# A message product moved between the two halves of an activation, and projection stores moved to GpSimd's queue, in a graph attention layer on one core

## The chip, the cores and the metric

One Trainium2 chip, one core of it. The metric is the device time of the kernel in microseconds (us), the median of several executions. PE is TensorE (its weight loads are listed apart as PEld), DVE is VectorE, ACT is ScalarE, POOL is GpSimd and SP is SyncE, which here only issues DMAs.

## What is computed

A graph attention layer over 12,500 nodes of 256 numbers and 200,000 edges sorted by receiver, 8 heads of 32, all in float32, then a residual sum and a layer norm:

```python
sent = jnp.einsum('ed,dhk->ehk', nodes[senders], Wi) + bi
recv = jnp.einsum('ed,dhk->ehk', nodes[receivers], Wj) + bj
x = mish(sent + recv)
logits = jnp.einsum('ehk,k->eh', x, a_w) + a_b
maxs = jax.ops.segment_max(logits, receivers, num_segments=n)
unnorm = jnp.exp(logits - maxs[receivers])
denom = jax.ops.segment_sum(unnorm, receivers, num_segments=n)
weights = unnorm / denom[receivers]
messages = sent * weights[:, :, None]
out = jax.ops.segment_sum(messages, receivers, num_segments=n)
...
x = _layernorm(x + _L0_gnn_ref(x, src, dst, ...), axis=-1)
```

## The kernel before

The program has two stages. Each engine has its own instruction stream written out by hand, and semaphores hold the streams together; no scheduler changes an order.

**Projection.** The nodes are cut into 98 tiles of 128 rows. For each tile `a`, SP loads the rows (`load_rows`, L430), PE transposes them (L802) and multiplies them by both weight matrices in six matmuls (`product`, L793). Splitting a float32 into a coarse and a fine part gives the matmuls their precision: ACT writes the coarse part of the transposed rows (L650), DVE the fine part (L998). DVE adds the bias (`add_bias`, L1013), which makes the sent half and the received half of the tile in `sr`. The received half is split again, by ACT (`split_hi`, L660) and DVE (`split_lo`, L1018), into `rhl`. POOL stores the sent half (L578), SP the received parts (`store_r`, L435). Every helper is called once a tile by `projected_tiles`; `past(v, a, n)` says that at least n tiles lie before this one, and the helpers run one or two tiles behind. On ACT, `project` of a tile does the coarse part of this tile and then `split_hi` of the tile just before. On DVE it does the fine part of this tile, `split_lo` of two tiles before and `add_bias` of the tile before. At the end SP writes the row starts to memory (L447) and reads them back (L451), and a flag made of them (L1311 to L1319) opens the main loop.

**Main loop.** The 98 blocks of 128 receiving nodes each have up to 18 tiles of 128 edges, in six groups of three. One group is one slot, so there are 588 slots and six slots, g = 0 to 5, in a block. In a slot:

- POOL issues three gathers of 128 sent rows (L593), each of 1 KB a row, through its own descriptors;
- PE adds sent and received rows into `z_ps`, half 0 and then half 1 (L832, L835), does the scores of the group two slots before (L847), the transposes of a selection two slots ahead (L859), some small work, and the sum of messages twelve slots behind (L900);
- ACT takes exp of z (L672), the last step of the group before in two halves (L678), a square (L683), in g = 5 the exponentials `p` of a whole block (L688), a copy of the selection (L694) and a logarithm (L730);
- DVE cuts the exp (L1090), makes the Mish product of the group before in two halves (L1098), selections for five slots ahead (L1138), small work that differs from slot to slot, and the message product of the group eleven slots behind (L1167, one instruction for three tiles).

Four dependencies matter for the change. PE may write half 0 of z of slot s+1 only when DVE has finished half 0 of the Mish product of slot s-1, and half 1 only after half 1 (`h_done`, L829). DVE's cut of slot s waits for ACT's exp of slot s. The first message product of a block stands in slot g = 5 and waits for `p_done`, the exponentials that ACT makes in that same slot. And PE's second step of the block scan (L884, in g = 3) waits for the two scans of DVE in g = 2 (L1077, L1079).

Of the kernel before, what the change touches and what calls it, by code (L numbers as in the profile page):

```python
# [29 lines left out]
F32 = mybir.dt.float32  # L30
# [73 lines left out]
def gnn_program(nc, x, src, dst, wi, bi, wj, bj, aw, ab, out):  # L104
# [15 lines left out]
    with ctx:  # L120
# [270 lines left out]
        def past(v, a, n):  # L391

            return (XBUFS * v + a if isinstance(v, int) else 2 * XBUFS + a) >= n
# [7 lines left out]
        def _(sp):  # L401
# [29 lines left out]

            def store_r(v, a):
                sp.wait_ge(s_rlo, v * XBUFS + (a + 1))
                sp.sem_inc(sp_passed, 1)
                sp.dma_start(r_dram[bass.ds(v * (XBUFS * P) + a * P, P), :],  # L435
                             rhl[:, a].bitcast(F32).rearrange("p a b -> p (a b)")).then_inc(s_r_out[a], 16)

            def project(v, a):
                load_rows(v, a)
                if past(v, a, XBUFS):  # L440
                    store_r(v - 1, a)

            projected_tiles(sp, project)

            last_stores = [(t // XBUFS, t % XBUFS) for t in range(blocks - XBUFS, blocks)]
            sp.wait_ge(s_starts_i, 1)
            sp.dma_start(ptr_dram.rearrange("(b a) -> b a", a=1), starts_i[0:bounds, :]).then_inc(s_starts_d, 16)  # L447
            for v, a in last_stores[:2]:
                store_r(v, a)
            sp.wait_ge(s_starts_d, 16)  # L450
            sp.dma_start(starts[0:1, :], ptr_dram.rearrange("(a b) -> a b", a=1)).then_inc(s_starts, 16)  # L451
            for v, a in last_stores[2:]:
                store_r(v, a)
            sp.wait_ge(s_starts, 16)
# [96 lines left out]
        def _(pool):  # L551
# [23 lines left out]
            def store_s(v, a):  # L575
                pool.wait_ge(s_sr, v * XBUFS + (a + 1))
                pool.sem_inc(pool_passed, 1)
                pool.dma_start(s_dram[bass.ds(v * (XBUFS * P) + a * P, P), :],  # L578
                               sr[:, a, 0:D]).then_inc(s_s_out[a], 16)

            projected_tiles(pool, store_s)
            for a in range(XBUFS):
                pool.wait_ge(s_s_out[a], stored(a))
# [56 lines left out]
        def _(act):  # L640
# [5 lines left out]
            def project(v, a):  # L646
                act.wait_ge(s_xtr, v * XBUFS + (a + 1))
                if past(v, a, 2):
                    act.wait_ge(s_proj, v * XBUFS + (a - 1))
                act.activation(xT_part[:, a % 2, 0].rearrange("p k n -> p (k n)"), z_ps[:, a % 2, 0, 0:2 * P],  # L650
                               ACT.Copy).then_inc(s_xhi, 1)
                if past(v, a, 1):
                    split_hi(v, a - 1)

# [6 lines left out]

            projected_tiles(act, project)
            split_hi(0, blocks - 1)

# [268 lines left out]
        def _(dve):  # L933
# [62 lines left out]
            def project(v, a):  # L996
                dve.wait_ge(s_xhi, v * XBUFS + (a + 1))
                dve.tensor_tensor(xT_part[:, a % 2, 1].rearrange("p k n -> p (k n)"), z_ps[:, a % 2, 0, 0:2 * P],  # L998
                                  xT_part[:, a % 2, 0].rearrange("p k n -> p (k n)").bitcast(F32),
                                  ALU.subtract).then_inc(s_xlo, 1)  # L1000
                if past(v, a, 2):
                    split_lo(v, a - 2)
                if past(v, a, 1):
                    add_bias(v, a - 1)
                if isinstance(v, int) and (v, a) == (1, 0):
# [14 lines left out]

            projected_tiles(dve, project)
            split_lo(0, blocks - 2)
            add_bias(0, blocks - 1)
            split_lo(0, blocks - 1)
# [27 lines left out]
            def blocks_path():  # L1052
# [22 lines left out]
                def scans(k):  # L1075
# [5 lines left out]
                                                  frame_flat(logit, k)[:, ::-1], -BIG, ALU.add, ALU.max)  # L1081

                def slot(i, g):

# [6 lines left out]

                    j, h = behind(i, g, 1)
                    if j.exists:
                        if j.positive(GROUPS, h - 1):
                            dve.wait_ge(score_done, j.count(GROUPS, h - 1))
                        for hf in range(2):
                            dve.wait_ge(r_done, j.count(2 * GROUPS, 2 * h + hf + 1))
                            dve.scalar_tensor_tensor(h_buf[:, 1 - par, hf], e_buf[:, 1 - par, hf], 0.5,  # L1098
                                                     z_ps[:, 1 - par, hf, 0:COLS], ALU.subtract,
                                                     ALU.mult).then_inc(h_done, 1)  # L1100
                    if g == 1 and third.exists:
# [59 lines left out]

                    j, h = behind(i, g, 11)
                    if j.exists:
                        dve.wait_ge(p_done, j.count(1, 1))
                        rows = s_buf[:, j.buf, GROUP * h:GROUP * (h + 1), :]
                        sent = rows[:, :, 0:D].rearrange("p j (h c) -> p j h c", h=HEADS)
                        dve.tensor_tensor(sent, sent, rows[:, :, D:ROW][:, :, :, None].broadcast_to([P, GROUP, HEADS, HD]),  # L1167
                                          ALU.mult).then_inc(msg_done, 1)
                    if g == 0 and fourth.exists:
# [182 lines left out]
```

## Time and profile before

| | us |
|---|---|
| median of 3 runs | 2864.92 (2864.12 to 2869.32) |
| the profiled execution, its own time | 2869.2 |
| its span in the profile | 2867.5 |
| span of projection, up to the first gather of the main loop | 255.5 |

The profiled execution is the slowest of the runs shown, 4.3 us above the median. Busy time is given for each engine; the names L593 and so on are lines of the kernel before. An idle time is listed before the instruction that ended it, with what released it.

### The profile page before, as it was taken

The numbers are of one execution on the slowest core, as the hardware profiler recorded it, in microseconds if no ns is written. First come the engines' busy times: TensorE is split into PE (matmuls) and PEld (weight loads), VectorE is DVE, ScalarE is ACT, GpSimd is POOL, SyncE is SP. The second block draws the span as 40 slices with busy tenths as digits, with TensorE's granted clock in tenths as the row PEclk, the third lists the DMA queues.
The fourth block names the chain that finished last, engine by engine and source line by source line (L and its number), as shares of the span: only waits on it lengthen the run. The fifth ranks groups of instructions, "written<-read, shape, count | busy, mean of one in ns | idle before, by whom it ended". The sixth has DMA issues, their size and how long they took to land.

```text
span 2867.5 us, 68648 instructions
## 1 busy us (share of the span) xinstructions
PE 2589.0 (90%) x19806; PEld 1955.2 (68%) x19806; DVE 2523.8 (88%) x7306; ACT 2268.0 (79%) x4510; POOL 2095.5 (73%) x1876
## 2 busy tenths in 40 slices
PE   6886899999999999999999999999999999999997
PEld 4564677767776776766677676667777777777675
DVE  5665899999999999999999999999999999999997
ACT  2334888888888888888888888888888888888885
POOL 2224777777777777777777777777777777777773
PEclk9998999999999999999999999999999999999999
DMA  5775333333333433333333333334333333343331
GB/s 182 241 241 170 107 114 113 110 107 112 111 107 112 114 109 108 113 110 109 108 112 111 107 112 113 107 107 115 108 109 113 112 110 108 111 115 108 108 109 53
DMA packets 191481, 340.27 MB, mean 119 GB/s; under 512 B 68196, under 2 KB 106475, under 8 KB 191414
## 3 DMA queue, kind: packets, MB, share of 16 engines
q0 software_dynamic: 89712, 245.83, 30.0%
q1 hardware_dynamic: 101736, 94.06, 10.6%
q8 instruction: 14, 0.23, 0.0%
q14 instruction: 19, 0.16, 0.0%
HBM read 288.37 MB, written 52.95 MB: 119 GB/s over the span
## 4 chain that ended last, share of the span: by engine, by line
PE 32%; POOL 24%; issue 18%; DMA 13%; ACT 7%; DVE 5%; ACTq 0%; POOLq 0%; DVEq 0%; SPq 0%
POOL s_buf L593 24%; DMA s_buf<-sent_rows,src_i 12%; PE pm L900 10%; PE z_ps L832 7%; PE z_ps L835 6%; PE pm L847 4%; PE pm L859 3%; DVE sr L1013 2%; ACT e_buf L672 2%; ACT e_buf L678 2%; ACT xT_part L650 1%; DVE rhl L1018 1%; ACT selT L694 1%; ACT e_buf L683 1%; ACT e_buf L730 1%
## 5 line engine op out<-in xcount | busy, mean ns | idle before, releaser
L593 POOL DMA_INDIRECT s_buf<-sent_rows,src_i x1764 | 2034.7, 1153 | 546.0 <-issue 492.5
L900 PE MATMUL pm<-s_buf,sel 128*128 128x264 f32 x3528 | 902.3, 392 | 19.4 <-DVE s_buf L1167 16.6
L832 PE MATMUL z_ps<-ident,s_buf 128*128 128x128 f32 x3528 | 594.9, 277 | 190.8 <-DMA s_buf<-sent_rows,src_i 131.5
L672 ACT ACTIVATE e_buf<-z_ps 128x768 f32<-128x768 f32 x588 | 474.3, 807 | 346.1 <-PE z_ps L835 345.4
L900 PEld LDWEIGHTS pm<-s_buf,sel 128*128 128x128 f32 x3528 | 624.3, 190 | 116.8 <-DVE s_buf L1167 34.3
L835 PE MATMUL z_ps<-selT,r_buf 128*128 128x384 f32 x2352 | 702.8, 380 | 0.0
L832 PEld LDWEIGHTS z_ps<-ident,s_buf 128*128 128x128 f32 x3528 | 425.9, 140 | 378.6 <-DVE h_buf L1098 165.5
L1098 DVE SCALAR_TENSOR_TENSOR h_buf<-e_buf,z_ps 128x384 f32<-128x384 f32 x1176 | 593.5, 545 | 0.0
L1167 DVE TENSOR_TENSOR s_buf<-s_buf 128x768 f32<-128x768 f32 x588 | 551.3, 938 | 0.3 <-ACT s_buf L688 0.3
L678 ACT ACTIVATE e_buf<-e_buf 128x384 f32<-128x384 f32 x1176 | 544.6, 514 | 0.0
L683 ACT ACTIVATE e_buf<-e_buf 128x768 f32<-128x768 f32 x588 | 491.1, 835 | 39.1 <-DVE e_buf L1090 36.0
L1090 DVE TENSOR_SCALAR e_buf<-e_buf 128x768 f32<-128x768 f32 x588 | 336.2, 572 | 200.7 <-ACT e_buf L672 195.5
L730 ACT ACTIVATE e_buf<-e_buf 128x768 f32<-128x768 f32 x588 | 492.9, 838 | 0.0
L1138 DVE TENSOR_SCALAR sel<-node_col,dl 128x128 f32<-128x128 f32 x1764 | 411.3, 303 | 1.1
L847 PE MATMUL pm<-h_buf,score_w 128*32 128x128 f32 x7056 | 374.9, 279 | 0.4 <-DVE h_buf L1098 0.4
L835 PEld LDWEIGHTS z_ps<-selT,r_buf 128*128 128x128 f32 x2352 | 355.4, 191 | 0.0
L859 PE MATMUL pm<-ident,sel 128*128 128x128 f32 x1764 | 322.2, 292 | 11.6 <-DVE sel L1138 10.1
L847 PEld LDWEIGHTS pm<-h_buf,score_w 128*32 128x32 f32 x7056 | 217.1, 109 | 147.9 <-issue 147.2
L694 ACT ACTIVATE selT<-pm 128x384 fp32r<-128x384 f32 x588 | 286.6, 487 | 12.1 <-PE pm L859 12.1
L859 PEld LDWEIGHTS pm<-ident,sel 128*128 128x128 f32 x1764 | 182.9, 141 | 128.5 <-issue 115.8
L793 PE MATMUL z_ps<-w_part,xT_part 128*128 128x512 f32 x588 | 167.2, 421 | 30.2 <-DVE xT_part L998 29.3
L578 POOL DMA_DIRECT2D sent_rows<-sr x98 | 52.9, 540 | 170.6 <-DVE sr L1013 170.6
(97 smaller groups left out, 1795.1 us busy)
## 6 DMA issues: line engine op xcount, KB each, us to landing
s_buf<-sent_rows,src_i POOLq DMA_INDIRECT x1764, 3.3
received_rows<-rhl SPq DMA_DIRECT2D x98, 256.0 KB, 2.0
r_buf<-received_rows SPq DMA_DIRECT2D x98, 256.0 KB
sent_rows<-sr POOLq DMA_DIRECT2D x98, 128.0 KB, 2.2
xt<-in_x_dram SPq DMA_DIRECT2D x97, 128.0 KB, 2.2
x_buf<-in_x_dram SPq DMA_DIRECT2D x97, 128.0 KB, 2.3
out_dram<-y_buf SPq DMA_DIRECT2D x97, 128.0 KB
src_i<-src_padded SPq DMA_DIRECT2D x98, 9.0 KB
```

Source lines behind the costliest of these rows:

```text
L593: pool.indirect_dma_start(out=s_buf[:, k, t, 0:D], out_offset=None, in_=s_dram, in_offset=bass.IndirectOffsetOnAxis(ap=src_i[:, k, t:t + 1 ...
L672: act.activation(e_buf[:, par], z_ps[:, par, :, 0:COLS], ACT.Exp).then_inc(exp_done, 1)
L678: act.activation(e_buf[:, 1 - par, hf], e_buf[:, 1 - par, hf], ACT.Exp, scale=-1.0).then_inc(r_done, 1)
L683: act.activation(e_buf[:, par], e_buf[:, par], ACT.Square, bias=1.0).then_inc(sq_done, 1)
L730: act.activation(e_buf[:, par], e_buf[:, par], ACT.Ln, bias=1.0).then_inc(ln_done, 1)
L832: pe.matmul(z_ps[:, par, hf, t * P:(t + 1) * P], s_buf[:, k, GROUP * g + t, f], ident[:, :], is_transpose=True, start=t == 0, stop=False)
L835: last = pe.matmul(z_ps[:, par, hf, 0:COLS], r_buf[:, k, part, f], selT[:, par, :], start=False, stop=part == 1)
L847: last = pe.matmul(lt_ps[32 * t:32 * t + 32, :], score_w[:, v, hf, :], h_buf[:, par, hf, t * P:(t + 1) * P], start=v == 0 and hf == 0, sto ...
L859: last = pe.transpose(selT_ps[:, t * P:(t + 1) * P], sel[:, j.buf, GROUP * h + t, :], ident[:, :])
L900: last = pe.matmul(acc_ps, sel[:, j.buf, t, :], s_buf[:, j.buf, t, :], start=t == 0, stop=t == TILES - 1)
L1098: dve.scalar_tensor_tensor(h_buf[:, 1 - par, hf], e_buf[:, 1 - par, hf], 0.5, z_ps[:, 1 - par, hf, 0:COLS], ALU.subtract, ALU.mult).then_i ...
L1167: dve.tensor_tensor(sent, sent, rows[:, :, D:ROW][:, :, :, None].broadcast_to([P, GROUP, HEADS, HD]), ALU.mult).then_inc(msg_done, 1)
```

## The change

The main loop's message product leaves its place near the end of DVE's slot and is put between the two halves of the Mish product, which become a function `mish` of one half. In the projection, ACT's `split_hi` runs two tiles behind instead of one; on DVE `add_bias` and `split_lo` change places; and the stores of the received parts go from SP's queue to POOL's, two tiles behind the store of the sent half. SP then has only the loads in this stage, and its write and read of the row starts follow the last load directly.

```diff
@@ sync: projection
-            def project(v, a):
-                load_rows(v, a)
-                if past(v, a, XBUFS):
-                    store_r(v - 1, a)
-            projected_tiles(sp, project)
+            projected_tiles(sp, load_rows)
...
             sp.dma_start(ptr_dram.rearrange("(b a) -> b a", a=1), starts_i[0:bounds, :]).then_inc(s_starts_d, 16)
-            for v, a in last_stores[:2]:
-                store_r(v, a)
             sp.wait_ge(s_starts_d, 16)
@@ gpsimd: store_s
                                sr[:, a, 0:D]).then_inc(s_s_out[a], 16)
+                if past(v, a, 2):
+                    store_r(v, a - 2)
+            def store_r(v, a):
+                pool.wait_ge(s_rlo, v * XBUFS + (a + 1))
+                pool.sem_inc(pool_passed, 1)
+                pool.dma_start(r_dram[bass.ds(v * (XBUFS * P) + a * P, P), :],
+                               rhl[:, a % XBUFS].bitcast(F32).rearrange("p a b -> p (a b)")).then_inc(
+                                   s_r_out[a % XBUFS], 16)
@@ scalar: project
-                if past(v, a, 1):
-                    split_hi(v, a - 1)
+                if past(v, a, 2):
+                    split_hi(v, a - 2)
@@ vector: project
+                if past(v, a, 1):
+                    add_bias(v, a - 1)
                 if past(v, a, 2):
                     split_lo(v, a - 2)
-                if past(v, a, 1):
-                    add_bias(v, a - 1)
@@ vector: slot
+                    if behind(i, g, 1)[0].exists:
+                        mish(*behind(i, g, 1), 1 - par, 0)
+                    j, h = behind(i, g, 11)
+                    if j.exists:
+                        dve.wait_ge(p_done, j.count(1, 1))
+                        rows = s_buf[:, j.buf, GROUP * h:GROUP * (h + 1), :]
+                        sent = rows[:, :, 0:D].rearrange("p j (h c) -> p j h c", h=HEADS)
+                        dve.tensor_tensor(sent, sent, rows[:, :, D:ROW][:, :, :, None].broadcast_to([P, GROUP, HEADS, HD]),
+                                          ALU.mult).then_inc(msg_done, 1)
+                    if behind(i, g, 1)[0].exists:
+                        mish(*behind(i, g, 1), 1 - par, 1)
...
-                    j, h = behind(i, g, 11)
-                    if j.exists:
-                        dve.wait_ge(p_done, j.count(1, 1))
...
```

In the order of DVE's instructions of the main loop, g = 4 and g = 5 of a block stood like this before (e_buf is the cut, h_buf the Mish product, s_buf the message product):

```order
L1090 TENSOR_SCALAR e_buf<-e_buf 128x768
L1098 SCALAR_TENSOR_TENSOR h_buf<-e_buf,z_ps 128x384 x2
L1120 COPY logit<-pm 128x2x8
L1138 TENSOR_SCALAR sel<-node_col,dl 128x128 x3
L1077 SCALAR_TENSOR_TENSOR fwd<-pen,logit 128x160
L1079 SCALAR_TENSOR_TENSOR bwd<-pen,logit 128x160
L1167 TENSOR_TENSOR s_buf<-s_buf 128x3x256
L1173 TENSOR_TENSOR top<-fwd,bwd 128x144
L1195 TENSOR_TENSOR diff<-logit,top 128x144
L1090 TENSOR_SCALAR e_buf<-e_buf 128x768
L1098 SCALAR_TENSOR_TENSOR h_buf<-e_buf,z_ps 128x384 x2
L1138 TENSOR_SCALAR sel<-node_col,dl 128x128 x3
```

The same stretch of DVE's order in the changed kernel, whose line numbers differ (L1094 is the cut, L1084 the Mish product, L1104 the message product):

```order
L1094 TENSOR_SCALAR e_buf<-e_buf 128x768
L1084 SCALAR_TENSOR_TENSOR h_buf<-e_buf,z_ps 128x384
L1104 TENSOR_TENSOR s_buf<-s_buf 128x3x256
L1084 SCALAR_TENSOR_TENSOR h_buf<-e_buf,z_ps 128x384
L1128 COPY logit<-pm 128x2x8
L1146 TENSOR_SCALAR sel<-node_col,dl 128x128 x3
L1073 SCALAR_TENSOR_TENSOR fwd<-pen,logit 128x160
L1075 SCALAR_TENSOR_TENSOR bwd<-pen,logit 128x160
L1174 TENSOR_TENSOR top<-fwd,bwd 128x144
L1196 TENSOR_TENSOR diff<-logit,top 128x144
L1094 TENSOR_SCALAR e_buf<-e_buf 128x768
L1084 SCALAR_TENSOR_TENSOR h_buf<-e_buf,z_ps 128x384
```

The message product now splits the Mish pair, and `top`, which reads what the scan before it wrote, follows that scan directly. On DVE in the projection, one tile of the loop was in this order before:

```order
L998 TENSOR_TENSOR xT_part<-z_ps,xT_part 128x256
L1018 TENSOR_TENSOR rhl<-sr,rhl 128x256
L1013 TENSOR_TENSOR sr<-z_ps,bias 128x512
L998 TENSOR_TENSOR xT_part<-z_ps,xT_part 128x256
L1018 TENSOR_TENSOR rhl<-sr,rhl 128x256
```

and one tile of it is now in this order (L994, L1009 and L1014 are the same three instructions):

```order
L994 TENSOR_TENSOR xT_part<-z_ps,xT_part 128x256
L1009 TENSOR_TENSOR sr<-z_ps,bias 128x512
L1014 TENSOR_TENSOR rhl<-sr,rhl 128x256
L994 TENSOR_TENSOR xT_part<-z_ps,xT_part 128x256
L1009 TENSOR_TENSOR sr<-z_ps,bias 128x512
```

Bias and fine split have changed places; nothing was added.

## Rows read from the trace of the kernel before

**Rows 1.** Page, part 5, the gathers: busy, mean ns, idle before.

```profile
L593 POOL DMA_INDIRECT s_buf<-sent_rows,src_i x1764 | 2034.7, 1153 | 546.0 <-issue 492.5
```

**Rows 2.** Waits of the steady loop: who for whom, us, times, longest.

```profile
POOL s_buf L593 <- issue: 469.0, 1539, 0.3
...
PE z_ps L832 <- DMA s_buf<-sent_rows,src_i: 125.8, 162, 2.0
```

**Rows 3.** Busy time of the cuts alone in the steady loop (count in brackets).

```profile
360.00:2820.00 2460.00, 319.30 (x560) 1.00 0.39 110
```

**Rows 4.** Timeline of POOL: start, us, instruction, idle before.

```profile
1533.65 1.91 POOL L593 DMA_INDIRECT s_buf<-sent_rows,src_i  x1 [0.30 <-issue]
...
1539.32 0.95 POOL L593 DMA_INDIRECT s_buf<-sent_rows,src_i  x1 [0.30 <-issue]
```

**Rows 5.** Timeline of DVE, g = 1 to g = 5 and on.

```profile
1526.21 0.55 DVE L1090 TENSOR_SCALAR e_buf<-e_buf 128x768 f32<-128x768 f32 x1
...
1529.89 0.56 DVE L1090 TENSOR_SCALAR e_buf<-e_buf 128x768 f32<-128x768 f32 x1
...
1533.35 0.92 DVE L1167 TENSOR_TENSOR s_buf<-s_buf 128x768 f32<-128x768 f32 x1
1534.20 0.54 DVE L1090 TENSOR_SCALAR e_buf<-e_buf 128x768 f32<-128x768 f32 x1
1534.67 1.00 DVE L1098 SCALAR_TENSOR_TENSOR h_buf<-e_buf,z_ps 128x384 f32<-128x384 f32 x2
...
1538.17 0.56 DVE L1090 TENSOR_SCALAR e_buf<-e_buf 128x768 f32<-128x768 f32 x1
...
1542.26 0.31 DVE L1195 TENSOR_TENSOR diff<-logit,top 128x144 f32<-128x144 f32 x1
1543.52 0.56 DVE L1090 TENSOR_SCALAR e_buf<-e_buf 128x768 f32<-128x768 f32 x1 [0.95 <-ACT e_buf L672]
...
1547.39 0.56 DVE L1090 TENSOR_SCALAR e_buf<-e_buf 128x768 f32<-128x768 f32 x1 [0.28 <-ACT e_buf L672]
...
1551.88 0.56 DVE L1090 TENSOR_SCALAR e_buf<-e_buf 128x768 f32<-128x768 f32 x1
```

**Rows 6.** Timeline of PE: a z that waited for Mish, its end, one for a gather.

```profile
1527.28 0.55 PE L832 MATMUL z_ps<-ident,s_buf 128*128 128x128 f32 x3 [0.42 <-DVE h_buf L1098]
...
1541.80 0.49 PE L832 MATMUL z_ps<-ident,s_buf 128*128 128x128 f32 x3
```

**Rows 7.** Timeline of ACT in the slot g = 5.

```profile
1542.68 0.81 ACT L672 ACTIVATE e_buf<-z_ps 128x768 f32<-128x768 f32 x1 [1.72 <-PE z_ps L835]
...
1544.94 0.46 ACT L688 ACTIVATE s_buf<-diff 128x144 f32<-128x144 f32 x1
```

**Rows 8.** Timeline of the projection, one tile.

```profile
149.85 1.67 PE L793 MATMUL z_ps<-w_part,xT_part 128*128 128x512 f32 x6 [0.32 <-DVE xT_part L998]
...
150.76 0.42 ACT L660 ACTIVATE rhl<-sr 128x256 fp32r<-128x256 f32 x1 [1.42 <-DVE sr L1013]
...
151.09 0.37 ACT L650 ACTIVATE xT_part<-z_ps 128x256 fp32r<-128x256 f32 x1
...
151.35 0.41 PE L802 MATMUL z_ps<-ident,xt 128*128 128x128 f32 x2
151.47 0.54 POOL L578 DMA_DIRECT2D sent_rows<-sr  x1 [1.64 <-DVE sr L1013]
151.49 0.42 DVE L998 TENSOR_TENSOR xT_part<-z_ps,xT_part 128x256 fp32r<-128x256 f32 x1 [0.76 <-ACT xT_part L650]
151.83 0.41 DVE L1018 TENSOR_TENSOR rhl<-sr,rhl 128x256 fp32r<-128x256 f32 x1
...
152.16 0.68 DVE L1013 TENSOR_TENSOR sr<-z_ps,bias 128x512 f32<-128x512 f32 x1
```

**Rows 9.** The bias sums alone in the projection: stretch, busy (count), clock, DMA share, GB/s.

```profile
67.00:241.00 174.00, 54.65 (x80) 1.00 0.71 241
```

**Rows 10.** Timeline of DVE at the end of the projection.

```profile
250.14 0.25 DVE L1311 TENSOR_TENSOR runs<-starts 1x98 f32<-1x98 int32 x1 [3.41 <-DMA starts<-row_starts]
```

More of the change, by code:

```diff
@@ L430, in load_rows @@
                 sp.dma_start(xt[0:rows, a, :], x[bass.ds(v * (XBUFS * P) + a * P, rows), :]).then_inc(s_xt[a], 16)
[L432 to L436, printed above, removed]
-            def project(v, a):
-                load_rows(v, a)
-                if past(v, a, XBUFS):
-                    store_r(v - 1, a)
-            projected_tiles(sp, project)
-            last_stores = [(t // XBUFS, t % XBUFS) for t in range(blocks - XBUFS, blocks)]
+            projected_tiles(sp, load_rows)
             sp.wait_ge(s_starts_i, 1)
             sp.dma_start(ptr_dram.rearrange("(b a) -> b a", a=1), starts_i[0:bounds, :]).then_inc(s_starts_d, 16)
-            for v, a in last_stores[:2]:
-                store_r(v, a)
             sp.wait_ge(s_starts_d, 16)
             sp.dma_start(starts[0:1, :], ptr_dram.rearrange("(a b) -> a b", a=1)).then_inc(s_starts, 16)
-            for v, a in last_stores[2:]:
-                store_r(v, a)
             sp.wait_ge(s_starts, 16)
@@ L579, in store_s @@
                                sr[:, a, 0:D]).then_inc(s_s_out[a], 16)
+                if past(v, a, 2):
[6 more added lines that the diff above has]
+                                   s_r_out[a % XBUFS], 16)
             projected_tiles(pool, store_s)
+            store_r(0, blocks - 2)
+            store_r(0, blocks - 1)
             for a in range(XBUFS):
@@ L662, in _ @@
             projected_tiles(act, project)
+            split_hi(0, blocks - 2)
             split_hi(0, blocks - 1)
@@ L1021, in _ @@
             projected_tiles(dve, project)
+            add_bias(0, blocks - 1)
             split_lo(0, blocks - 2)
-            add_bias(0, blocks - 1)
             split_lo(0, blocks - 1)
@@ L1081, in scans, with mish @@
                                                   frame_flat(logit, k)[:, ::-1], -BIG, ALU.add, ALU.max)
+                def mish(j, h, par, hf):
+                    if hf == 0 and j.positive(GROUPS, h - 1):
+                        dve.wait_ge(score_done, j.count(GROUPS, h - 1))
+                    dve.wait_ge(r_done, j.count(2 * GROUPS, 2 * h + hf + 1))
+                    dve.scalar_tensor_tensor(h_buf[:, par, hf], e_buf[:, par, hf], 0.5, z_ps[:, par, hf, 0:COLS],
+                                             ALU.subtract, ALU.mult).then_inc(h_done, 1)
                 def slot(i, g):
@@ L1090, in slot @@
                         dve.tensor_scalar(e_buf[:, par], e_buf[:, par], E_MAX, None, ALU.min).then_inc(cut_done, 1)
-                    j, h = behind(i, g, 1)
+                    if behind(i, g, 1)[0].exists:
+                        mish(*behind(i, g, 1), 1 - par, 0)
+                    j, h = behind(i, g, 11)
                     if j.exists:
[L1094 to L1100, printed above, removed]
+                        dve.wait_ge(p_done, j.count(1, 1))
[5 more added lines that the diff above has]
+                        mish(*behind(i, g, 1), 1 - par, 1)
                     if g == 1 and third.exists:
@@ L1160, in slot @@
                         dve.tensor_scalar(den[:, :], acc_ps[:, D:ROW], 1e-30, None, ALU.max).then_inc(den_done, 1)
-                    j, h = behind(i, g, 11)
-                    if j.exists:
-                        dve.wait_ge(p_done, j.count(1, 1))
[L1165 to L1168, printed above, removed]
                     if g == 0 and fourth.exists:
```

## The prediction

> **What bounds the kernel now.** I read the page's groups first, then the waits, then the timelines of a steady block and of one projection tile.
>
> In the main loop GpSimd sets the pace. The group of gathers shows 1153 ns for each and idle time that the profile calls issue [rows 1]; in the waits that idle time is never over 0.3 us, 1539 times in the steady stretch [rows 2]. So GpSimd does one gather after another and waits for nobody. PE waits for gathers to land [rows 2]. Six slots hold 18 gathers. At (1153 + 300) ns they make 26.2 us a block; the cuts, one a slot, give 2460 / 560 = 4.393 us a slot, or 26.36 us a block [rows 3]. The two agree, and 26.36 is the number to beat.
>
> A gather is not always that long. At 1539.32 it takes 0.95 us, at 1533.65 1.91 us [rows 4]. The long one begins 0.30 us into a message product (1533.35 to 1534.27), which the cut of the next slot follows with no gap until 1534.74 [rows 5]; the gather ends 0.8 us after that, about as long as an undisturbed one needs. So a VectorE instruction that reads only SBUF can hold a gather up at its start. 18 undisturbed gathers would be 18 x 1.25 = 22.5 us. Stalls cost 3.9 us a block.
>
> The other engines are close behind. VectorE starts its slots back to back where no gap is printed: 3.68 us for g = 1 (1526.21 to 1529.89), 4.31 for g = 2, 3.97 for g = 3, and for g = 0 4.49 [rows 5]. g = 4 has work from 1538.17 to 1542.57, of which the last 0.08 overlaps the next start as elsewhere: 4.32. VectorE is idle 0.95 us before the cut at 1543.52 and 0.28 us before that at 1547.39: such slack is what a longer dependency can use.
>
> The projection is a loop of ScalarE and VectorE. Its tile takes 174 / 80 = 2.175 us [rows 9]. ScalarE's coarse split L660 waits 1.42 us for the bias sum of the tile before, and only then comes L650, on which L998 waits 0.76 us, then L1018, then the next bias sum [rows 8]: 0.33 (L660 to L650) + 0.40 (to L998) + 0.34 (to L1018) + 0.33 (to L1013) + 0.68 + 0.04 = 2.12 us, the period within 0.06. PE waits 0.32 us for it in each tile.
>
> **Projection, after.** ScalarE's split two tiles behind finds its bias sum long done, so L650 follows the transposes at once and the loop is open. The longest engine is then PE: 1.50 us from the first product matmul to the transposes (149.85 to 151.35) and about 0.3 us for those two until the next product can begin [rows 8], 1.80. VectorE's three instructions take 0.34 + 0.34 + 0.60 = 1.3 us, ScalarE's two 0.8 us. GpSimd issues two stores for 0.54 each [rows 8], near 1.4 us with the register work. I take 1.85 us, since the DMA share of 0.71 [rows 9] would rise to 0.71 x 2.175 / 1.85 = 0.83; bounds 1.80 and 2.175 (nothing won, if transfers take over). Some 91 tiles lie behind the pause of tile 4: 91 x 0.325 = 30 us. The swap of L1013 and L1018 by itself costs nothing, as it makes the bias sum earlier and nobody waits for the fine part but the store. The row starts go out some 7 us before the last products instead of behind two stores, so the wait of 3.41 us [rows 10] goes. Together -33 us, bounds 0 and -38.
>
> The store that moves to GpSimd issues one DMA a tile, 98 in all. SP's loads are no longer held behind it. On GpSimd it stands behind a store that waits for a younger bias sum, so it finds its data ready; and the buffer it frees is asked for about four tiles later, some 7 us.
> The Trainium skill, "DMA: Bandwidth & Descriptors", section "SWDGE vs HWDGE vs iDMA", speaks against this move: descriptors that GpSimd writes suffer when VectorE holds the shared SBUF port, and those of the sync queue do not. Here the trace does not show it: the store at 151.47 lies over L998 and L1018 and takes 0.54 us all the same. By the rule each of two stores might wait out L1018, up to 0.41 us each, 2.2 us a tile, and the 30 us would be gone; by the row they stay.
>
> **Main loop, after.** With the message product between its halves, Mish half 1 ends later, and PE's half 1 of z, the exp, and the next cut hang on it. From one cut to the next this chain is: cut to Mish half 0, 0.47 (1534.20 to 1534.67); half 0, 0.46; message product until the next start, 0.85 (1533.35 to 1534.20); half 1 to its end, 0.54 (all [rows 5], the pair's 1.00 us being two of 0.54 that overlap); 0.06 until a waiting z starts (half 0 ends at 1527.22, PE starts at 1527.28) and 0.05 that such a start is slower than a primed one [rows 5, 6]; z half 1 to exp 0.88 (1541.80 to 1542.68) [rows 6, 7]; exp to cut 0.84 [rows 5, 7]. Sum 4.15; with rounding I take 4.18 us. Before, without the 0.85, it was under 3.4 us and hidden.
>
> Slot by slot, each the longer of chain and VectorE's own work:
> g = 0: 4.49 of work, plus 0.11, because one small step now directly follows the step whose result it reads, where the message product lay between: 4.60.
> g = 1: 3.8 of work, chain 4.18.
> g = 2: 4.31.
> g = 3: chain 4.18, plus 0.06: the scans of g = 2 now end 0.85 us later, and L884 on PE waits for them; I estimate 0.3 us, most of it in PE's slack.
> g = 4: 4.32 + 0.11 for the same reason (`top` behind its scan): 4.43.
> g = 5: here the message product waits for `p_done`. ScalarE's L688 ends at 1545.40, 1.88 us after the cut at 1543.52 [rows 5, 7]; Mish half 1 is queued behind the wait. The product would have started 0.93 us after the cut. Since the exp comes earlier in a slot that VectorE bounds, I take the start at 1.82: the wait is 0.89, the slot 5.07.
> Sum 26.8 us a block against 26.36. That is +0.44 x 96 blocks with messages = +42 us. The gathers are then no longer the last: split up, the locks of message product, cut and selections meet a gather less often in a row, and GpSimd needs at most about what it needs now, running up to 18 gathers ahead. Bounds: +20 us (26.57: no growth in g = 0, 3, 4) and +65 us (0.1 us more in g = 1, 3, 5 or so).
>
> **Sum.** +42 - 33 = +9 us on the profiled 2869.2, which is 4.3 above the median. Set on the median 2864.9: 2874; I say 2875.
>
> **The rivals.**
> (1) Faster: the gathers are freed and the chain does not bind. For it: every stall of [rows 4] is VectorE's, and breaking up the run from message product to cut shortens stalls. If g = 5 cost nothing and g = 1 and 3 kept their 4.0, the block would be about 26.0 and the loop would lose 0.4 x 96 = 35 us; with the projection 2865 - 35 - 33 = 2797. With the loop merely unchanged it is 2832. Against it: h_done is one wait per half, in order on PE, and p_done is made in the same slot. It decides as soon as the block stays under 26.7 us (then 33 us outweigh the loop). The Trainium skill, "SBUF — State Buffer", section "🔬 SBUF: two separate sides", says that a VectorE instruction with two SBUF inputs shuts out a GpSimd one that reads SBUF, for its whole length; the long gather agrees, and the Mish product, which reads PSUM, would leave a door open on both sides. Chance 0.20.
> (2) The gathers stay the bound and fall in worse with the new places: a stall of 0.95 us in each slot instead of the mean 0.65 would give 22.5 + 5.7 = 28.2 us a block, +1.8 x 96 = +175; half way, +85 us, 2917. Chance 0.10.
> (3) The projection does not move (transfers or GpSimd's queue take the place of the split), the loop pays: 2865 + 42 - 3 = 2904. For it the DMA share 0.71 [rows 9]; against it that PE, not DMA, is waited for. Chance 0.10.
> (4) My forecast, 0.60, own range 2855 to 2898. Of it 0.42 lies over +5.7 us, 0.14 within and 0.04 below.
>
> **Numbers.** 0.2% (5.7 us) is what a measurement can tell here from no change. Slower 0.42 + 0.10 + 0.10 = 0.62, same 0.14 + 0.02 of rival 1, faster 0.04 + 0.18. The range 2838 to 2908 takes in (3), most of (4) and the milder part of (1); it leaves out (2) and the far part of (1).
>
> **What would show it.** Right: a gap before Mish half 1's z on PE with VectorE as the releaser; in g = 5 idle time before the message product released by L688, near 0.9 us; slots of 4.2 us in g = 1; PE no longer waiting for gathers, and gathers released by L900. Bias sums 1.85 us apart, ScalarE's split without its wait, the first gather some 33 us sooner. Wrong: gathers still end to end with issue gaps alone, or a block at or under 26.4 us.

## The result and the profile after

The changed kernel takes 2899.39 us (median of 4 runs, 2893.92 to 2901.13), the kernel before beside it 2867.12 us (2864.12 to 2870.23). The ratio is 1.0109 [1.009, 1.0128]: slower by 1.1%. The forecast was 2875, its range 2838 to 2908. The profiled execution took 2901.13 us with a span of 2899.4 us.

The split of the time goes by the first gather and the cuts. The first gather starts at 222.28 where it was 255.53: the projection won 33 us. A loop block of six slots takes longer by 0.62 us, some 60 us over 96 blocks. First the page: the gathers, the message product, the cuts (columns as in [rows 1]), then the shares of the chain that ended last by engine.

```profile
L588 POOL DMA_INDIRECT s_buf<-sent_rows,src_i x1764 | 2066.6, 1172 | 561.0 <-issue 478.1
L1104 DVE TENSOR_TENSOR s_buf<-s_buf 128x768 f32<-128x768 f32 x588 | 558.8, 951 | 80.0 <-ACT s_buf L684 80.0
L1094 DVE TENSOR_SCALAR e_buf<-e_buf 128x768 f32<-128x768 f32 x588 | 331.7, 564 | 123.5 <-ACT e_buf L668 123.2
...
PE 33%; DVE 32%; issue 17%; ACT 13%; DMA 2%; DVEq 1%; POOL 0%; POOLq 0%; ACTq 0%; SPq 0%
```

That chain was PE 32%, POOL 24%, DMA 13%, ACT 7% and DVE 5% before. GpSimd and the transfers have left it, VectorE and ScalarE have come in: the loop between Mish, z, exp and cut now sets the pace. The waits of the steady loop (who for whom: us, times, longest) say the same, against [rows 2]:

```profile
POOL s_buf L588 <- issue: 446.4, 1465, 0.3
...
PEld z_ps L828 <- DVE h_buf L1084: 325.7, 496, 1.6
PE z_ps L828 <- DVE h_buf L1084: 165.3, 214, 1.3
...
POOL s_buf L588 <- PE pm L896: 75.0, 183, 1.1
DVE s_buf L1104 <- ACT s_buf L684: 74.5, 91, 0.8
```

PE waits for Mish. 183 gathers were released by a freed buffer (L896 is the old L900), the longest after 1.1 us, where in the kernel before none of these waits was over 0.3 us, the pause that every gather has. The message product waits 0.8 us for `p` once a block. PE's waits for gathers [rows 2] are gone. The two traces show how far the gathers run ahead: from the end of a slot's last gather to the start of its z (medians for g = 0 to 5) 2.1 to 2.2 us pass in the kernel before, and 15.4 to 16.8 us now. The cuts alone, over the stretch of [rows 3]:

```profile
360.00:2820.00 2460.00, 307.71 (x547) 1.00 0.37 108
```

2460 / 547 = 4.497 us a slot, 26.98 a block. VectorE's timeline over one block (start, us, instruction, idle before), from the cut of g = 2 to that of the next g = 1, against [rows 5]; L1084 is Mish, one half each:

```profile
1530.00 0.56 DVE L1094 TENSOR_SCALAR e_buf<-e_buf 128x768 f32<-128x768 f32 x1 [0.35 <-ACT e_buf L668]
...
1534.32 0.52 DVE L1094 TENSOR_SCALAR e_buf<-e_buf 128x768 f32<-128x768 f32 x1
...
1538.47 0.56 DVE L1094 TENSOR_SCALAR e_buf<-e_buf 128x768 f32<-128x768 f32 x1 [0.22 <-ACT e_buf L668]
...
1542.88 0.55 DVE L1094 TENSOR_SCALAR e_buf<-e_buf 128x768 f32<-128x768 f32 x1
1543.35 0.55 DVE L1084 SCALAR_TENSOR_TENSOR h_buf<-e_buf,z_ps 128x384 f32<-128x384 f32 x1
1544.71 0.96 DVE L1104 TENSOR_TENSOR s_buf<-s_buf 128x768 f32<-128x768 f32 x1 [0.81 <-ACT s_buf L684]
1545.59 0.55 DVE L1084 SCALAR_TENSOR_TENSOR h_buf<-e_buf,z_ps 128x384 f32<-128x384 f32 x1
...
1547.97 0.56 DVE L1094 TENSOR_SCALAR e_buf<-e_buf 128x768 f32<-128x768 f32 x1 [0.45 <-ACT e_buf L668]
...
1549.78 0.55 DVE L1084 SCALAR_TENSOR_TENSOR h_buf<-e_buf,z_ps 128x384 f32<-128x384 f32 x1
1550.25 0.43 DVE L1055 TENSOR_SCALAR dl<-dst_i,nbase 128x18 f32<-128x18 int32 x1
...
1552.69 0.56 DVE L1094 TENSOR_SCALAR e_buf<-e_buf 128x768 f32<-128x768 f32 x1
```

From cut to cut that is 4.32 (g = 2), 4.15 (g = 3), 4.41 (g = 4), 5.09 (g = 5) and 4.72 (g = 0). In g = 5 the product stands 0.81 us waiting for the exp of the softmax, with Mish half 1 behind it. The cuts that wait (0.35, 0.22, 0.45 us) wait for an exp, and the exp for z, whose half 1 starts some 0.05 us after Mish half 1 has ended.

For the projection the bias sums alone, in the first 120 us of the stretch of [rows 9] (stretch, busy and count, clock, DMA share, GB/s), before and after:

```profile
67.00:187.00 120.00, 37.59 (x56) 1.00 0.70 241
```

```profile
67.00:187.00 120.00, 46.94 (x68) 0.99 0.86 298
```

A tile takes 120 / 68 = 1.76 us instead of 120 / 56 = 2.14. Undisturbed, PE needs 1.61 us a tile, and ScalarE's split L655 now waits above all for the store of the buffer that it overwrites (75 times, 77 us in all over 60 to 200 us). PE's gaps are rare. In the one of 2.02 us, the last line, PE waits for VectorE's fine part L994, and that stands behind ScalarE, which had waited 3.21 us (until 142.36) for such a store. Timelines of PE, of ScalarE, of PE:

```profile
151.66 1.63 PE L789 MATMUL z_ps<-w_part,xT_part 128*128 128x512 f32 x6
153.27 1.63 PE L789 MATMUL z_ps<-w_part,xT_part 128*128 128x512 f32 x6
```

```profile
153.42 0.42 ACT L655 ACTIVATE rhl<-sr 128x256 fp32r<-128x256 f32 x1 [1.09 <-DMA received_rows<-rhl]
```

```profile
143.62 2.04 PE L789 MATMUL z_ps<-w_part,xT_part 128*128 128x512 f32 x6 [2.02 <-DVE xT_part L994]
```

### The profile page after: what moved, and what is told of

Its sections match the earlier page's. It is cut to its first block, busy times and chain, and to the rows that moved or that the text cites. A ratio compares the mean times of both kernels' runs of the same rounds, so it can differ in the third digit from the quotient of the medians.

```text
span 2899.4 us, 68582 instructions
## 1 busy us (share of the span) xinstructions
PE 2627.7 (91%) x19806; PEld 1944.8 (67%) x19806; DVE 2573.9 (89%) x7306; ACT 2294.9 (79%) x4510; POOL 2180.6 (75%) x1974
## 4 chain that ended last, share of the span: by engine, by line
PE 33%; DVE 32%; issue 17%; ACT 13%; DMA 2%; DVEq 1%; POOL 0%; POOLq 0%; ACTq 0%; SPq 0%
DVE h_buf L1084 11%; PE pm L896 9%; ACT e_buf L668 8%; PE z_ps L828 8%; PE z_ps L831 7%; DVE s_buf L1104 6%; DVE sel L1146 4%; ACT e_buf L674 3%; PE pm L843 2%; PE z_ps L789 2%; DVE e_buf L1094 2%; ACT s_buf L684 2%; PE pm L855 2%; DVE y_buf L1045 1%; DVE fwd L1073 1%
## 5 line engine op out<-in xcount | busy, mean ns | idle before, releaser
L588 POOL DMA_INDIRECT s_buf<-sent_rows,src_i x1764 | 2066.6, 1172 | 561.0 <-issue 478.1
L896 PE MATMUL pm<-s_buf,sel 128*128 128x264 f32 x3528 | 898.2, 391 | 2.2 <-DVE y L1191 1.7
L828 PE MATMUL z_ps<-ident,s_buf 128*128 128x128 f32 x3528 | 615.3, 284 | 207.0 <-DVE h_buf L1084 186.1
L828 PEld LDWEIGHTS z_ps<-ident,s_buf 128*128 128x128 f32 x3528 | 405.9, 141 | 454.9 <-DVE h_buf L1084 342.3
L896 PEld LDWEIGHTS pm<-s_buf,sel 128*128 128x128 f32 x3528 | 626.0, 191 | 86.6 <-DVE s_buf L1104 3.3
L1084 DVE SCALAR_TENSOR_TENSOR h_buf<-e_buf,z_ps 128x384 f32<-128x384 f32 x1176 | 639.5, 544 | 0.0
L1104 DVE TENSOR_TENSOR s_buf<-s_buf 128x768 f32<-128x768 f32 x588 | 558.8, 951 | 80.0 <-ACT s_buf L684 80.0
L1094 DVE TENSOR_SCALAR e_buf<-e_buf 128x768 f32<-128x768 f32 x588 | 331.7, 564 | 123.5 <-ACT e_buf L668 123.2
L1146 DVE TENSOR_SCALAR sel<-node_col,dl 128x128 f32<-128x128 f32 x1764 | 398.4, 286 | 1.2
L789 PEld LDWEIGHTS z_ps<-w_part,xT_part 128*128 128x128 f32 x588 | 107.8, 197 | 43.1 <-DVE xT_part L994 21.7
```

Source lines behind the costliest of these rows:

```text
L588: pool.indirect_dma_start(out=s_buf[:, k, t, 0:D], out_offset=None, in_=s_dram, in_offset=bass.IndirectOffsetOnAxis(ap=src_i[:, k, t:t + 1 ...
L828: pe.matmul(z_ps[:, par, hf, t * P:(t + 1) * P], s_buf[:, k, GROUP * g + t, f], ident[:, :], is_transpose=True, start=t == 0, stop=False)
L896: last = pe.matmul(acc_ps, sel[:, j.buf, t, :], s_buf[:, j.buf, t, :], start=t == 0, stop=t == TILES - 1)
L1084: dve.scalar_tensor_tensor(h_buf[:, par, hf], e_buf[:, par, hf], 0.5, z_ps[:, par, hf, 0:COLS], ALU.subtract, ALU.mult).then_inc(h_done, 1)
L1146: last = dve.tensor_scalar(sel[:, j.buf, t, :], node_col[:, :], dl[:, j.buf, t:t + 1], None, ALU.is_equal)
```

## The experiments

Each expectation was written before its run. Theory A is the prediction's: the chain over Mish half 1 now sets the pace, g = 5 worst. Theory B is its rival: the gathers do, and the product's new place only changes how they are held up. The table collects the times; the ratio is to the kernel before, run beside each; a block is six times 2240 us over the number of cuts in 360 to 2600 us, the last column the mean gather over 400 to 2600 us.

```
kernel                                         us       ratio  [interval]        block   gather ns
after                                         2899.39   1.0109 [1.0090, 1.0128]  26.99   1178
before                                        2867.12   1                        26.30   1158
e1 loop of after, projection of before        2929.53   1.0208 [1.0190, 1.0226]  26.99   1176
e2 loop of before, projection of after        2839.85   0.9891 [0.9874, 0.9909]  26.35   1160
e3 after, product behind both Mish halves     2760.06   0.9617 [0.9600, 0.9634]  25.55   1115
e4 after, only g=5 behind both                2887.40   1.0058 [1.0038, 1.0077]  26.93   1190
e8 e3, but g=5 split                          2847.16   0.9920 [0.9904, 0.9937]  26.46   1166
e9 e3, but g=5 at its old place               2732.92   0.9517 [0.9500, 0.9534]  25.26   1098
e5 late split, stores stay with SP            2867.61   0.9987 [0.9977, 0.9997]  26.35   1159
e6 stores on GpSimd, nothing else             2882.22   1.0036 [1.0022, 1.0050]  26.40   1163
e7 before, product for 2 of 8 heads only      2640.12   0.9184 [0.9168, 0.9199]  24.00   1030
e10 e2, product as three instructions         3004.11   1.0474 [1.0456, 1.0492]  28.12   1260
```

**The two parts alone.** e1 takes over the loop's edits only, e2 the projection's only.

> The projection of the kernel before with the main loop of the changed one. Chain theory (the product lengthens the way from the cut over the second Mish half, z and exp to the next cut, and waits for p in g = 5): the loop costs all of its +62 us without the projection's help, 2867 + 62 = 2929 us, block 26.97 us. Rival (the two parts work on each other, for instance through the phase at which gathers enter the loop): clearly other than 2929, by more than 10 us.

> The projection of the changed kernel with the main loop of before. If the parts add up: 2867 - 31 = 2836 us, block 26.3 us, gathers end to end. If what the projection won is given back in the loop: 2850 or more.

+2.08% and -1.09% add to +0.99%, the whole change to +1.09%. The difference of 0.1% is within the intervals: the parts show no interaction, and each can be studied by itself.

Where a block's time goes is told best by the mean length of its slots, from cut to cut, over 400 to 2600 us:

```
          g=0   g=1   g=2   g=3   g=4   g=5   sum
before    4.48  4.02  4.48  4.63  4.76  3.92  26.3
after     4.76  4.25  4.31  4.15  4.41  5.09  27.0
e3        4.65  3.82  4.28  4.09  4.56  4.17  25.6
e4        4.76  4.25  4.31  4.78  4.57  4.25  26.9
e8        4.65  3.82  4.28  4.09  4.53  5.10  26.5
e9        4.65  3.82  4.28  4.10  4.55  3.86  25.3
```

**e3: the product behind both halves.**

```
+mish(*behind(i, g, 1), 1 - par, 1)
 j, h = behind(i, g, 11)
 if j.exists:  ...                      # message product
-mish(*behind(i, g, 1), 1 - par, 1)
```

> The changed kernel, but with the message product behind both Mish halves instead of between them: still early in the slot, with the same pairs of dependent steps. Chain theory: the second Mish half is on time again, the chain falls to 3.4 us, the wait for p holds no Mish half, and a block is VectorE's own work or the gathers: 25.6 to 26.3 us, in all 2770 to 2840 us. Rival (the early place itself costs, by dependent steps that now follow each other directly and by gathers that fall in with other instructions): the block stays at 26.7 us or more, 2870 us or more.

139 us faster than after, and more than expected: one call moved, and the kernel is 3.8% faster than before. The slots say where: 0.92 us of the 1.4 us a block came back in g = 5 and 0.43 in g = 1. The chain is short again, and the gathers are quicker too, 1115 ns for each against 1178. The two views are the gathers over 400 to 2600 us and the wait for `p` over 400 to 2700 us:

```profile
L588 POOL DMA_INDIRECT s_buf<-sent_rows,src_i x1550 | 1728.9, 1115 | 472.4 <-issue 454.1 <-PE pm L896 18.3
```

```profile
DVE s_buf L1107 <- ACT s_buf L684: 33.2, 90, 0.4
```

The wait has shrunk to 0.4 us, and only the product and what comes behind it stand in it, no Mish half. VectorE now hardly waits for anything else, and z starts 2.1 to 3.0 us after its slot's last gather, in g = 3 as close as in the kernel before: VectorE's own work and the gathers both bound this kernel, or nearly so.

**e4: only g = 5 not split.** The product of g = 5 goes behind both halves, the five others stay between.

```
+if g != GROUPS - 1:
+    message(i, g)
 mish(..., 1)
+if g == GROUPS - 1:
+    message(i, g)
```

> The changed kernel, but in g = 5 alone the message product stands behind both Mish halves. Chain theory: g = 5 falls from 5.09 to about 4.2 us, the other slots stay; block 26.1 us, or 26.2 to 26.3 where gathers become the bound; 2899 - 70 to -85 = 2815 to 2830 us. Rival (the wait for p is hidden and the product's 0.85 us in every slot is all that counts): under -20 us.

A miss. 12 us came back (15 by the two ratios) where 70 to 85 were expected. g = 5 did fall, from 5.09 to 4.25 us, but g = 3 rose from 4.15 to 4.78 and g = 4 from 4.41 to 4.57. The waits show why, and the group of gathers the size:

```profile
PE z_ps L828 <- DMA s_buf<-sent_rows,src_i: 89.3, 220, 0.9
```

```profile
L588 POOL DMA_INDIRECT s_buf<-sent_rows,src_i x1473 | 1753.3, 1190 | 448.9 <-issue 413.8 <-PE pm L896 35.0
```

PE waits for gathers again, which it hardly did in after, and z starts 2.0 to 2.1 us behind its slot's last gather, where it was 15.4 to 16.8. 18 x (1190 + 300) ns = 26.8 us, nearly the block of 26.9. So the chain of after asks for 27.0 us and the gathers of e4 for 26.8 to 26.9, close below: shortening the chain uncovers them. Theory A was right on what binds in after, theory B on what binds 0.1 us under it once g = 5 is not split. The gathers of after itself, by their own mean, ask for 18 x (1178 + 300) ns = 26.6 us.

**e8: only g = 5 split**, the reverse, to price the wait for `p` where the gathers have room.

> As the kernel with the product behind both Mish halves (2760 us, 25.6 us a block), but in g = 5 alone the product stands between the halves. It prices the wait for p by itself. Chain theory: g = 5 goes from 4.18 to about 5.1 us, as there the second Mish half waits 0.9 us, and the block to 26.5 us: 2760 + 85 = 2845 us. Rival (gathers decide, the wait does nothing that they would not hide): 2760 to 2780 us.

87 us slower than e3 (0.9 us a block), as expected, and in the table of slots only g = 5 has changed by more than 0.03 us. This is the price of Mish half 1 behind the wait for `p`. The gathers are slower here too (1166 ns), but they run ahead: z starts 6.6 to 8.4 us behind the last gather and PE waits for none.

The prices do not add. Set against e3, the split in g = 5 alone costs 87 us (e8), in the five other slots alone 127 us (e4), in all six 139 us (after).

**e9: in g = 5 the product goes back to its old place**, behind `den`, the others stay behind both halves.

```
 dve.tensor_scalar(den[:, :], acc_ps[:, D:ROW], ...)
+if g == GROUPS - 1:
+    message(i, g)
```

> As the kernel with the product behind both Mish halves, but in g = 5 it stands behind the selections and the row sums' minimum, near its old place, so that VectorE waits 0.43 us less for p. If VectorE's own work bounds that kernel: block 25.6 - 0.4 = 25.2 us, 2720 us. Rival (gathers bound it, z starts 2 to 3.6 us behind the last gather there): within 10 us of 2760, or as much worse as stalls happen to fall.

27 us faster than e3, where 40 were expected: the product no longer waits for `p`, g = 5 falls from 4.17 to 3.86 us, and it is the best version, 4.8% under the kernel before and 5.7% under after. The cuts over 360 to 2600, of after and of e9:

```profile
360.00:2600.00 2240.00, 280.30 (x498) 1.00 0.37 108
```

```profile
360.00:2600.00 2240.00, 301.18 (x532) 1.00 0.41 115
```

**e7: a shorter product.** The kernel before with the product over 2 of the 8 heads; three quarters of that multiplication are left out.

```
-dve.tensor_tensor(sent, sent, rows[:, :, D:ROW][...].broadcast_to([P, GROUP, HEADS, HD]), ALU.mult)
+dve.tensor_tensor(sent[:, :, 0:2], sent[:, :, 0:2],
+                  rows[:, :, D:D + 2][...].broadcast_to([P, GROUP, 2, HD]), ALU.mult)
```

> The kernel before with a message product that multiplies only the first 2 of 8 heads (work left out; the rest of the sum stays without its weight), in its old place. Theory that gathers set the pace of the kernel before and this instruction holds them up: stalls fall, the mean gather from 1153 to about 1050 ns, the block from 26.3 to 24.0 to 25.0 us, 2867 - 130 to -220 us. Rival (gathers are only long because they have time, and the dependencies set the pace): VectorE's relief is off the path, the block stays at 26 us or more.

234 us faster, a little more than expected, 2.3 us a block. GpSimd's row fell from 1158 to 1030 ns though nothing of GpSimd's own was changed: the product's length does hold gathers up. 18 x 0.128 = 2.3 us, but that alone does not prove which engine sets the pace, as gathers issued end to end always add up to the block, and VectorE's own work fell too. That the gathers set the pace before rests on this together with PE's waits for them [rows 2] and the 2.1 us from gather to z.

```profile
L588 POOL DMA_INDIRECT s_buf<-sent_rows,src_i x1472 | 1734.4, 1178 | 466.4 <-issue 398.9 <-PE pm L896 67.5
```

```profile
L593 POOL DMA_INDIRECT s_buf<-sent_rows,src_i x1649 | 1698.3, 1030 | 502.7 <-issue 475.5 <-PE pm L900 27.1
```

(The first is after, the second e7, both over 400 to 2600.)

**e10: three products in a row.** e2 with the product as three instructions, each on a third of the data.

```
-dve.tensor_tensor(sent, sent, rows..., ALU.mult).then_inc(msg_done, 1)
+for t in range(GROUP * h, GROUP * (h + 1)):
+    last = dve.tensor_tensor(<tile t>, ...)
+last.then_inc(msg_done, 1)
```

> The changed projection with the loop of before (2840 us), the message product in its old place, but as three instructions of one tile each instead of one of three tiles: the same numbers, shorter instructions back to back. If a gather waits for one instruction: its stall is at most 0.35 us instead of 0.95, the mean gather goes from 1160 to about 1070 ns and the block from 26.3 to 24.8 to 25.3 us, 2700 to 2750 us. Rival (a gather waits for the whole run of instructions that read SBUF alone): the block stays at 26.3 us, or grows by what VectorE does more, 2840 us or more.

The hope that gathers would slip in between two of the three did not come true: 164 us slower than e2. VectorE and GpSimd at one place of e10 (start, us, instruction):

```profile
1503.29 1.07 DVE L1164 TENSOR_TENSOR s_buf<-s_buf 128x256 f32<-128x256 f32 x3
1504.29 0.54 DVE L1086 TENSOR_SCALAR e_buf<-e_buf 128x768 f32<-128x768 f32 x1
1504.76 1.00 DVE L1094 SCALAR_TENSOR_TENSOR h_buf<-e_buf,z_ps 128x384 f32<-128x384 f32 x2
```

```profile
1503.16 2.50 POOL L588 DMA_INDIRECT s_buf<-sent_rows,src_i  x1 [0.31 <-issue]
```

The gather starts 0.13 us before three products and a cut that follow one another without a gap until 1504.83, and ends at 1505.66, 0.83 us after them, about an undisturbed gather's length. It looks as if its way was free only once the Mish ran, which reads PSUM. But it is not always so. In g = 5 of the same block:

```profile
1510.74 1.08 DVE L1164 TENSOR_TENSOR s_buf<-s_buf 128x256 f32<-128x256 f32 x3
```

```profile
1510.91 1.07 POOL L588 DMA_INDIRECT s_buf<-sent_rows,src_i  x1 [0.31 <-issue]
```

The first third ends at 1511.16 and the second follows at once, yet the gather ends at 1511.98, 0.82 us after the first third. Some 40 gathers of this run end so, one in about every second block. What decides whether a gather gets in between is not shown. TensorE's granted clock over the steady loop of this run was 0.98 against 1.00, too little for 5.8%, and the gathers grew by 0.1 us each, 1.8 us a block.

**e5 and e6: the two halves of the projection's change.** e5 splits two tiles behind and adds the bias first, but leaves the store of `received_rows` with SP. e6 moves only the store.

```
e5:  -if past(v, a, 1): split_hi(v, a - 1)      e6:  SP:   projected_tiles(sp, load_rows)
     +if past(v, a, 2): split_hi(v, a - 2)           POOL: +if past(v, a, 2): store_r(v, a - 2)
```

> The loop of before and the changed projection, but the stores of received rows stay on SP's queue, as before. If the late coarse split alone opens the loop of ScalarE and VectorE: the tile takes 1.7 us as in the changed kernel, and only the 3.4 us of the row starts are missing: 2840 us. Rival (SP's loads are held behind the stores, so the late split needs the other queue): the tile stays at 2.0 us or more, 2850 us or more.

> The kernel before with the stores of received rows on GpSimd's queue and nothing else changed. The loop of ScalarE and VectorE stays, 2.17 us a tile; only the row starts come earlier: 2867 - 3 = 2864 us. Rival (the queue, not the late split, made the projection faster): under 2845 us.

Both expectations failed. e5 gains 4 us (0.1%) where 27 were expected, as its rival had it, and e6 loses 10 where 3 were to be won. Bias sums over the same 120 us, e5 and then e6 (54 to 68 of them in the four kernels), and PE's wait in e5 over 60 to 200 us:

```profile
67.00:187.00 120.00, 38.74 (x56) 1.00 0.75 245
```

```profile
67.00:187.00 120.00, 36.95 (x54) 0.97 0.66 231
```

```profile
PEld z_ps L803 <- DMA xt<-in_x_dram: 36.3, 47, 1.6
...
PE z_ps L803 <- DMA xt<-in_x_dram: 21.2, 42, 1.2
```

In e5 the loop is open: ScalarE waits 0.7 us for bias sums where it waited 93.7 in the kernel before (60 to 200 us). But SP still stands before the store (61 times, 46.0 us in all), the later split makes that store's data later, and the load behind it comes late: PE now waits 47 times for its rows (first line), 4 times and 0.7 us in all in the kernel before. In e6 the loop of bias sum and split is still closed (ScalarE waits 88.9 us for bias sums in the stretch), so the move alone wins nothing. Why it costs 0.4% is not shown; its tile takes 120 / 54 = 2.22 us, and the granted clock in that stretch was 0.97. Only both together give the 31 us.

## Why the prediction was right in sign and 24 us short

**What bounds the kernel before: right**, as far as shown. PE waits for gathers, z starts 2.1 us behind the last of them, and a shorter VectorE product makes gathers and block shorter (e7).

**Projection, predicted -33 us: right, measured -31** (e2 beside its own kernel before: 0.0109 x 2871 us). The first gather came 33.25 us sooner. The tile went to 1.76 us, under the 1.85 taken and under the bound of 1.80: I had added the 0.3 us of transposes to PE's 1.50, but the next product starts 0.14 us behind their beginning, 1.61 in all. What keeps it from 1.61 is a term that I put at nothing, the reuse of `rhl` behind its store: the store now lands 3.2 us after its issue (median), 2.0 before, and the DMA share rose to 0.86 (0.83 predicted). That the store costs GpSimd 0.54 us and no more held:

```profile
152.57 0.54 POOL L570 DMA_DIRECT2D received_rows<-rhl  x1 [0.22 <-issue]
```

It lies beside L1014 (152.34 to 152.75) and L994, and all 98 of these stores took 0.54 us. The Trainium skill, "DMA: Bandwidth & Descriptors", section "🔬 SWDGE vs HWDGE vs iDMA", cited against this move in the prediction, speaks of GpSimd being locked out "during 2-port perf mode" of VectorE. The prediction applied that to L1018 (L1014 now); no run here shows the mode of that instruction, and these stores were not held.

But the prediction argued the move only as harmless. e5 shows that it is the half without which the other gives nothing.

**The chain, predicted 4.18 us a slot: right to 0.03**; its unrounded sum, 4.15, is what g = 3 took. Its terms read in the trace after: cut to half 0 0.47, half 0 to product 0.46, product to half 1 0.87; the slots bound by it took 4.15 (g = 3) and 4.19 (g = 1, median).

**g = 5, predicted 5.07 with a wait of 0.89: right**, 5.09 and 0.81. e8 prices it at 87 us by itself.

**The dependent pair, +0.11: right** as far as g = 4 shows it (4.43 predicted, 4.41). In the trace after, `top` starts at 1542.32, 0.03 us after the scan before it has ended, where a step that does not read its forerunner's result starts some 0.07 us before that one's end.

**g = 0, predicted 4.60: the step that failed**, together with the sum it went into. It took 4.76 (mean; 4.72 in the block shown). I took VectorE's own work there as it was before plus the dependent pair. But the step `dl` (L1055, L1059 before), which still follows Mish half 1, now always falls where a gather is under way. Its durations over the steady loop, minimum, median, maximum in ns, before and after:

```profile
L1059 DVE TENSOR_SCALAR dl<-dst_i,nbase x93: 225/229/233, 363.7 to 2785.2; 128x18 f32<-128x18 int32 x93
```

```profile
L1055 DVE TENSOR_SCALAR dl<-dst_i,nbase x92: 433/436/440, 362.8 to 2817.9; 128x18 f32<-128x18 int32 x92
```

```profile
1549.65 1.02 POOL L588 DMA_INDIRECT s_buf<-sent_rows,src_i  x1 [0.30 <-issue]
```

The gather ends at 1550.67 and `dl` at 1550.68, and in all 92 blocks the two ends lie within 0.03 us: `dl` takes 0.21 us more. The selections behind it start 0.59 us after the start of `dl` (median over 400 to 2600 us), 0.42 us in the kernel before and in e3: 0.17 us is what it costs, the 0.16 that g = 0 is too long. I had thought of a hold only as something that VectorE does to GpSimd. It goes the other way too. The Trainium skill ("SBUF — State Buffer", section "🔬 SBUF: two separate sides") says of the port pair that the two engines share that whoever starts first has it and "the other fully blocks"; that this pair is what holds `dl` is inferred. A gather under way is not enough by itself: L1060 (L1064 before) had one in all 91 blocks and took 0.16 us. In the kernel before it was the other way round: L1064 took 0.31 us and ended with a gather in 92 of 93 blocks, and `dl` never met one.

The slots as predicted add to 26.83 us; measured, as means over all blocks, they are 4.76, 4.25, 4.31, 4.15, 4.41 and 5.09, together 26.97. So g = 0 is 0.16 too long, g = 1 0.07 (in 31 of 92 blocks its cut takes some 0.75 us instead of 0.56, each time with a gather under way), and g = 3 0.09 too short: its 0.06 for the later scans did not come. That these errors partly cancel is luck. Together that is 0.14 a block, 13 us over 96; 3 more are my rounding of 26.83 to 26.8. From the first cut of the message blocks to the last the loop grew by 62 us instead of 42, so some 4 lie in its ends. With 2 us less from the projection and a kernel before that ran 2 us above the 2864.9, this makes the 24.

**The gathers "need at most about what they need now": wrong**, though it did not show in the time. Their mean rose, 1158 to 1178 ns, and to 1190 in e4. I and rival 1 had it that taking the product away from the cut would shorten the stalls. The door that rival 1 saw is there: in after some 360 of the 1472 gathers end 0.82 us after a product's end, so they went on as Mish half 1 took over, as this one behind the product that ended at 1536.17:

```profile
1535.27 1.73 POOL L588 DMA_INDIRECT s_buf<-sent_rows,src_i  x1 [0.30 <-issue]
```

But more gathers are held. Over 400 to 2600 us 57% of them take no more than 1 us before, 33% in after, 43% in e4 and 63% in e3. The mean fell only where the product moved behind the whole Mish pair in most slots (e3: 1115, e9: 1098) or was mostly left out (e7: 1030). Rival 2's mechanism is real and its size was too large: it took 0.95 us of stall a slot, and e4 shows 3 x (1190 - 950) ns = 0.72, which puts the gathers just under the chain.

**Why the split order holds more gathers stays open.** One long gather of after is this, of 2.54 us, under VectorE's run from 1532.28 to the end of the cut at 1534.84:

```profile
1532.42 2.54 POOL L588 DMA_INDIRECT s_buf<-sent_rows,src_i  x1 [1.04 <-PE pm L896]
```

What lies under it are mask steps, selections, scans and that cut, no product. It ends only 0.12 us after the run. Counted back by an undisturbed 0.95 us, it went on at 1534.01, where the first scan ends and the second one follows, so it did not wait out the run either. What counts may be where the gathers' starts fall among the runs, and that shifts with every slot length. No run held the one and varied the other, so this is argued, not shown.

**What e3 gains by the chain and what by the gathers** can be bounded. In after PE hardly ever waits for gathers, so its 27.0 us are the chain's and VectorE's. Its gathers as long as they were would have allowed 26.6 us. So taking the chain away is worth some 0.4 us a block by itself, an estimate, and the other 1.0 us to the 25.6 of e3 needed the quicker gathers as well. Neither was varied alone.

## What to carry to other kernels

When two engines share a loop, list for every place that an instruction could take what is queued behind it: one product between the two Mish halves instead of behind them cost 139 us; in g = 5 alone, where a Mish half is queued behind the wait for `p`, it costs 87. When two bounds lie close together, as chain and gathers do here within 0.1 to 0.4 us a block, removing one gives the difference and no more (e4: 12 us instead of 70 or more), so price both before you expect the sum. Shares of busy time do not tell which of the two binds; how long the data has been there when it is used does (2.1 us from gather to z where the gathers bind, 15 and more where they do not). A store that waits in the queue of the loads ties the loads to its data; move it before you make its data later (e5 alone wins 0.1%, e6 alone loses 0.4%, together they win 1.1%).

## What the runs showed of the hardware

- A gather that starts inside, or just ahead of, a run of VectorE instructions that read only SBUF can be held over several of them: 2.50 us over three products and a cut. It is not always the whole run: others of the same kernel got in after the first third of a product (1.07 us), and one of after, counted back by its undisturbed length, at the end of a scan that another scan followed. Cutting an instruction in three made the mean gather 1260 ns instead of 1160. In after, a gather that starts 0.46 us ahead of a product (1526.30, product 1526.76) takes its plain 0.95 us.
- The Trainium skill ("SBUF — State Buffer", section "🔬 SBUF: two separate sides") has the shared port pair held "for the whole instruction"; in the case of 2.50 us GpSimd did not get through between two instructions. That this lock is what acts is inferred from starts and ends.
- The reverse, a VectorE step of 0.23 us that ends with a gather: 0.43 us, in 92 of 92 blocks.
- Two direct stores a tile from GpSimd's queue took 0.54 us each beside VectorE's two-operand subtractions (all 98 stores of the received parts); they did not grow.
